# A fused mixer: the second norm one tile later, the widening in tiles two and three of four, and no loops on any engine

**Profile.** One profiled execution on the slowest core, in us unless ns is written; L12 is line 12 of the kernel. 1 busy time (PEld: TensorE's weight loads), 2 busy tenths in 40 slices (PEclk: granted clock), 3 DMA queues, 4 the chain that ended last, 5 costly groups with the idle time before them and its releaser, 6 DMA issues. The chain is left out here.

```text
span 4828.2 us, 121179 instructions
## 1 busy us (share of the span) xinstructions
PE 4325.3 (90%) x39924; PEld 3566.1 (74%) x39924; DVE 3193.5 (66%) x6762; ACT 2149.7 (45%) x5049; POOL 2345.0 (49%) x3277
## 2 busy tenths in 40 slices
PE   5259999999999999999989999999977999989999
PEld 3128777777777777777777777777756888878888
DVE  8456666666666666666666666666644666658888
ACT  3124444434444434444344444344435666655555
POOL 3026666556566656665656665566620000006666
PEclk9569999999999999999999999999988999999999
DMA  8120111111111111111111111111106666643333
GB/s 270 75 78 25 39 42 36 45 35 39 43 35 35 45 36 39 42 37 44 35 40 42 33 36 46 35 39 42 33 29 166 182 183 184 183 131 98 106 105 96
DMA packets 369510, 348.11 MB, mean 72 GB/s; under 512 B 24665, under 2 KB 342937, under 8 KB 359833
## 3 DMA queue, kind: packets, MB, share of 16 engines
q1 hardware_dynamic: 352028, 323.88, 22.6%
q10 hardware_dynamic: 16896, 16.78, 1.0%
HBM read 231.91 MB, written 108.66 MB: 71 GB/s over the span
## 5 line engine op out<-in xcount | busy, mean ns | idle before, releaser
L747 PE MATMUL bank<-w_bc,xnT 128*128 128x512 f32 x3072 | 815.3, 408 | 92.8 <-DVE rot L1189 52.4
L747 PEld LDWEIGHTS bank<-w_bc,xnT 128*128 128x128 f32 x3072 | 567.7, 191 | 238.2 <-issue 122.7
L950 ACT COPY turned_t<-bank 128x512 f32<-128x512 f32 x512 | 300.0, 586 | 947.8 <-PE bank L770 947.8
L1188 DVE TENSOR_TENSOR rot<-bank,par 128x512 f32<-128x512 f32 x512 | 352.2, 688 | 303.8 <-PE bank L747 177.9
L1483 PE MATMUL p_yc<-sig,toep 64*64 64x256 f32 (+14 forms) x16384 | 539.6, 282 | 14.5 <-issue 10.3
L1483 PEld LDWEIGHTS p_yc<-sig,toep 64*64 64x64 f32 x16384 | 476.2, 132 | 90.9 <-issue 44.2
L1077 POOL TENSOR_TENSOR steps<-upto,par 128x512 fp32r<-128x512 f32 x512 | 537.3, 1069 | 0.0
L1086 POOL TENSOR_TENSOR turned_b<-rot 128x512 f32<-128x512 f32 x256 | 325.6, 1272 | 179.6 <-DVE rot L1189 179.6
L1069 POOL TENSOR_TENSOR xnT<-xnT_raw,xnT 128x256 fp32r<-128x256 f32 x128 | 94.5, 739 | 605.8 <-ACT xnT L929 605.8
L1189 DVE TENSOR_TENSOR rot<-bank,par 128x512 f32<-128x512 f32 x512 | 348.0, 680 | 0.0
L1632 POOL MEMSET xT<- 128x258 f32 x1 | 0.3, 314 | 687.1 <-POOLq L1377 687.1
(11 more groups left out here) (259 smaller groups left out, 9701.4 us busy)
## 6 DMA issues: line engine op xcount, KB each, us to landing
toep<-taps_dram SPq DMA_DIRECT2D x256, 260.0 KB, 4.2
el<-el_dram SPq DMA_DIRECT2D x256, 128.0 KB, 3.0
xg<-arg_x SPq DMA_DIRECT2D x32, 512.0 KB, 4.7
xnT_dram<-xt_g ACTq DMA_DIRECT2D x32, 512.0 KB, 4.0
xnT_raw<-xnT_dram SPq DMA_DIRECT2D x128, 128.0 KB, 2.9
x_quad<-arg_x SPq DMA_DIRECT2D x32, 512.0 KB, 4.2
x_dram<-x_quad SPq DMA_DIRECT2D x32, 512.0 KB, 3.2
x0T_dram<-conv SPq DMA_DIRECT2D x32, 512.0 KB, 2.8
```

Source lines behind the costliest of these rows:

```text
L747: last = mm(p_bc[c][:, :], xnT[w.q % 2][p][:, k, :], w_bc[q][:, k, c * 1024 + g * W4:c * 1024 + (g + 1) * W4], start=(n == 0), stop=(n == ...
L950: s_.copy(turned_t[g][c][:, :], p_tr[:, :]).then_inc(s[f"copy_{BC[c]}"], 1)
L1188: v_.tensor_tensor(heads(rot1[c][:, :]), heads(p_bc[c][:, :]), cos, ALU.mult)
```

**Old kernel.**

| what | value |
|---|---|
| time, median of three | 4827.45 us |
| the profiled execution, its own time | 4829.95 us |
| span of that profile | 4828.2 us |
| TensorE matmul busy | 4325.3 us (90%), 39924 instructions |
| VectorE busy | 3193.5 us (66%) |
| GpSimd busy | 2345.0 us (49%) |
| ScalarE busy | 2149.7 us (45%) |
| L866, the widening, matmuls | 1152 of 406 ns, 310.0 us |
| L747, B and C projections, matmuls | 3072 of 408 ns, 815.3 us |

**Computes.**

```python
x = x + mixer(layernorm(x), ...)                 # scan over the tokens
x = x + ffn(layernorm(x), W_r, W_k, W_v, mu_r, mu_k)
# _L0_attn_b_ref on u = layernorm(x):
up = jnp.einsum('bld,de->ble', u, in_w) + in_b   # 256 -> 768 channels: "widen"
up = up.transpose(0, 2, 1)
uc = conv(up, short_w)[..., :L] + short_b        # three taps: "take_up", "taps"
x0, x1, v = uc[:, :D], uc[:, D:2*D], uc[:, 2*D:]
vx = v * x1                                      # "short_filter"
y = irfft(rfft(vx) * rfft(k))                    # long convolution, a later stage
x = x + ((y + vx * filt_bias) * x0) @ out_w + out_b
x = x + ffn(layernorm(x), W_r, W_k, W_v, mu_r, mu_k)
```

**Change tried.** The loops of the sync, scalar, GpSimd and vector engines are replaced by straight-line code for all rounds, and two semaphore increments of GpSimd that nothing waits on (`pool_go`) go. `residual2`, `layer_rstd 2` and `normalised 2` of the first half move from q == 3 to q == 0 of the next round, the second half moves later within q == 0, `x2n_over` moves to the end of q == 0, `x2_hi` and `x2_lo` to the start of q == 1, and the six shares of the widening stand at five places in q == 1 and one in q == 2; their taps follow them. `key` of the first half comes one place later in q == 2, behind `project_out`, and the store of x2 moves from q == 0 to q == 1. The bank table follows. No arithmetic changes.

```diff
-    Y_BANK, OUT_BANK, W_BANK = (1, 0, 1, 1), (1, 0, 1, 1), (0, 1, 1, 0, 1, 0)
+    Y_BANK, OUT_BANK, W_BANK = (1, 0, 1, 1), (1, 0, 1, 1), (1, 0, 1, 1, 0, 1)
     y_use, out_use = [(f"sum_over{q}", "mean_sq", 4, q - 2) for q in range(4)], [(f"project_out{q}", "residual1", 4, q - 2) for q in range(4)]
...
     key_use, r_use, v_use = ([(f"{what}{h}", by, 2, h - 2) for h in range(2)] for what, by in (("key", "relu"), ("receptance", "tanh"), ("value", "gated")))
-    BANK_POST = ((x2n_use[0], w_use[0], y_use[1], w_use[3], out_use[1], w_use[5], xn_use[0], key_use[0], r_use[1], v_use[1]),
-                 (y_use[0], x2n_use[1], out_use[0], w_use[1], w_use[2], w_use[4], y_use[2], xn_use[1], out_use[2], key_use[1], r_use[0], y_use[3], v_use[0], out_use[3]))
+    BANK_POST = ((x2n_use[0], y_use[1], w_use[1], out_use[1], w_use[4], xn_use[0], key_use[0], r_use[1], v_use[1]),
+                 (y_use[0], out_use[0], x2n_use[1], w_use[0], w_use[2], w_use[3], w_use[5], y_use[2], xn_use[1], out_use[2], key_use[1], r_use[0], y_use[3], v_use[0], out_use[3]))
...
-    PEELED, AHEAD = 4, 2
     Place = namedtuple("Place", "n q p")
-    def rounds(eng, body, unrolled=False):
-        def one(n, u):
-            known = isinstance(n, int)
+    def rounds(body):
+        for n in range(QUADS + 2):
             def tile(q, lag, step, *args):
-                if not known or 0 <= QUAD * n + q - lag < TILES:
-                    step(QUAD * n + (q - lag), Place(n + (q - lag) // QUAD, (q - lag) % QUAD, (u + (q - lag) // QUAD) % 2), *args)
+                i = QUAD * n + q - lag
+                if 0 <= i < TILES:
+                    step(i, Place(i // QUAD, i % QUAD, i // QUAD % 2), *args)
             def quad(lag, step, *args):
-                if not known or 0 <= n - lag < QUADS:
-                    step(n - lag, (u - lag) % 2, *args)
+                if 0 <= n - lag < QUADS:
+                    step(n - lag, (n - lag) % 2, *args)
             body(tile, quad, n)
-        if unrolled:
-            for n in range(QUADS + 2):
-                one(n, n % 2)
-            return
-        for n in range(PEELED):
-            one(n, n % 2)
-        with eng.Fori(PEELED // 2, (QUADS - AHEAD) // 2) as g:
-            for u in range(2):
-                one(2 * g + u, u)
-        for n in range(QUADS - AHEAD, QUADS + 2):
-            one(n, n % 2)
...
                     tile(q, 0, load_el)
-                    if q == 0:
-                        quad(2, store_x2)
                     if q == 1:
                         quad(-1, load_par)
+                        quad(2, store_x2)
                         quad(0, load_x)
...
                         quad(2, store_conv)
-            rounds(sp, body)
+            rounds(body)
             for step in ("store_x2", "store_x0", "store_vx"):
...
                     tile(q, 0, project_bc, 0, 0)
+                    if q == 2:
+                        quad(2, widen, 5)
                     if q == 3:
...
                     if q == 1:
-                        quad(2, widen, 2)
+                        quad(2, widen, 0)
                     if q == 2:
...
                     tile(q, 1, gram, 1)
-                    if q == 0:
-                        quad(2, x2n_over)
                     if q == 1:
-                        quad(2, widen, 3)
+                        quad(2, widen, 1)
                     if q == 3:
...
                     tile(q, 0, project_bc, 1, 0)
-                    if q == 0:
-                        quad(2, widen, 0)
                     if q == 1:
-                        quad(2, widen, 4)
-                    if q == 2:
-                        quad(1, key, 0)
+                        quad(2, widen, 2)
                     if q == 3:
...
                     tile(q, 2, project_out, n, q)
+                    if q == 1:
+                        quad(2, widen, 3)
+                    if q == 2:
+                        quad(1, key, 0)
                     tile(q, 1, outputs, 1)
...
                     if q == 0:
-                        quad(2, widen, 1)
+                        quad(2, x2n_over)
                     if q == 1:
-                        quad(2, widen, 5)
+                        quad(2, widen, 4)
                     if q == 2:
...
                     tile(q, 0, decay_logs, 1)
-            rounds(pe, body, unrolled=True)
+            rounds(body)
...
                     tile(q, 0, own_bounds, 0)
+                    if q == 1:
+                        quad(2, x2_hi, 0)
+                        quad(2, x2_hi, 1)
+                    if q == 2:
+                        quad(2, take_up, 5)
                     if q == 3:
...
                     if q == 0:
-                        quad(2, normalised, 2, 1)
+                        quad(2, normalised, 2, 0)
                     if q == 1:
-                        quad(2, take_up, 2)
+                        quad(2, take_up, 0)
                     if q == 2:
...
                     if q == 0:
-                        quad(2, x2_hi, 0)
-                        quad(2, x2_hi, 1)
+                        quad(2, normalised, 2, 1)
+                    if q == 1:
+                        quad(2, take_up, 1)
+                        quad(2, take_up, 2)
+                    tile(q, 0, copy_turned, 0, 1)
                     if q == 1:
                         quad(2, take_up, 3)
-                    if q == 0:
-                        quad(2, take_up, 0)
-                    if q == 1:
-                        quad(2, take_up, 4)
                     if q == 2:
                         quad(1, relu_squared, 0)
-                    tile(q, 0, copy_turned, 0, 1)
                     tile(q, 0, copy_turned, 0, 0)
-                    if q == 0:
-                        quad(2, take_up, 1)
                     if q == 1:
...
                         quad(1, normalised, 1, 1)
-                        quad(2, take_up, 5)
+                        quad(2, take_up, 4)
                     if q == 2:
                         quad(1, relu_squared, 1)
-                    if q == 3:
-                        quad(1, normalised, 2, 0)
-            rounds(act, body)
+            rounds(body)
...
                 wait_for(pool, "receptance", 2 * (n - 1) + 1)
-                pool.sem_inc(s["pool_go"], 1)
                 g_.tensor_tensor(x_before[:, :], x_last[:, :], keep[:, bass.ds(n, 1)].broadcast_to([128, KT]), ALU.mult)
...
                 wait_for(pool, "short_filter", n - 1)
-                pool.sem_inc(s["pool_go"], 1)
                 g_.tensor_tensor(up_kept[:, :, :], up_last[:, :, :], keep[:, bass.ds(n, 1)].unsqueeze(2).broadcast_to([128, 6, 2]), ALU.mult)
...
                     tile(q, 0, masked_steps, 0)
-                    if q == 0:
-                        quad(2, layer_rstd, 2, 1)
                     tile(q, 0, add_turned, 0, 1)
...
                     if q == 0:
+                        quad(2, layer_rstd, 2, 0)
                         quad(2, before_filter)
...
                     tile(q, 0, masked_steps, 1)
+                    if q == 0:
+                        quad(2, layer_rstd, 2, 1)
                     tile(q, 0, add_turned, 1, 0)
...
                         quad(0, layer_rstd, 1, 0)
-                        quad(1, layer_rstd, 2, 0)
-            rounds(pool, body)
+            rounds(body)
...
                     if q == 0:
-                        quad(2, residual2, 1)
+                        quad(2, residual2, 0)
                     if q == 1:
-                        quad(2, taps, 1)
+                        quad(2, x2_lo, 0)
+                        quad(2, x2_lo, 1)
+                    if q == 2:
+                        quad(2, taps, 4)
+                    tile(q, 1, weigh_gram, 0)
                     if q == 2:
                         quad(2, taps, 5)
-                    tile(q, 1, weigh_gram, 0)
                     tile(q, 0, rotate, 1, 1)
...
                     if q == 0:
-                        quad(2, x2_lo, 0)
-                        quad(2, x2_lo, 1)
+                        quad(2, residual2, 1)
                     if q == 1:
-                        quad(2, taps, 2)
+                        quad(2, taps, 0)
                     if q == 2:
...
                     if q == 1:
-                        quad(2, taps, 3)
+                        quad(2, taps, 1)
                     if q == 3:
...
                     tile(q, 0, rotate, 1, 0)
+                    if q == 1:
+                        quad(2, taps, 2)
                     tile(q, 1, carry_state)
...
                     tile(q, 1, take_y, 1)
+                    if q == 1:
+                        quad(2, taps, 3)
                     tile(q, 0, cut_decay, 0)
                     tile(q, 0, gate_values)
-                    if q == 0:
-                        quad(2, taps, 0)
-                    if q == 1:
-                        quad(2, taps, 4)
                     if q == 2:
...
```

(5 more changed lines are left out.)

**Forecast.** The prediction took TensorE to bound the mixer, busy 186 of 200 us. From 4827 us it took 160 (5.0 us x 32 groups) and 15 for loops, giving 4652; it predicted 4655 us, range 4590 to 4765.

**Effect.** Change in run time: -1.3%.

The changed kernel takes 4766.22 us (median of four runs, 4759.47 to 4775.44), against 4828.05 us before in the same comparison: ratio 0.9874, interval 0.9858 to 0.9890. That is 62 us saved where 172 us were forecast, and 1.2 us above the stated range.

A forecast was written before the change was run, and what follows sets the result against it.

The forecast's parts named there:

- TensorE bounds the mixer: In the mixer, TensorE is the limiting engine: busy 186 of 200 us, at a mean granted clock of 0.97.
- the loss sits in the first tile of four: First tile takes 29.6 us, second 23.6; without transposes and widenings 24.3 and 17.2, so the first loses 7.1 us.
- ScalarE's half of the norm at the end of tile four: Second norm's first half, ahead of ScalarE's copies of the scores' turned operands, was claimed to cause the first tile's 7.1 us loss.
- 2.1 us per quad for new waits: Allowance for VectorE's two residuals with moments and six widening shares alternating with taps, leaving 5.0 us x 32 groups = 160 us.
- How far the first tile would shrink: First tile of four, 29.6 us before: two widenings of 1.6 us each leave it, and the group gains 5.0 us.
- The widening in tiles two and three: Six widening shares alternate with the taps over two banks; their new waits fall under the 2.1 us left per group.
- The loops: VectorE's stops at loop turns, 3.1 us each: 41 to 55 us over 13 turns, 15 taken because some overlaps counted waits.
- The strongest way to a slower kernel: VectorE's residuals in tile one and taps in tile two delay rotations; TensorE waits 9 us a group: about 4890 us, slower 0.06.

**Why the prediction was wrong.**

**The main cause of the measured outcome.** The change saves 62 us, and the runs divide this into parts. Straight-line code alone, in the old order, takes 4798.0 us against 4827.1: 29 us. The new order of the steps is worth the other 32 us (4798.0 to 4766.2), or 1.0 us for each of the 32 groups of four tiles (a quad), not the 160 us that were forecast. The traces divide it by place, against the old order without loops: the first tile of four falls from 28.73 to 23.77 us, of which 2.8 us are two shares of the widening that left, so 2.2 us are gained; tiles two and three, which take these shares, lose 1.5 us beyond them. So little is gained in the first tile because the second norm's chain (VectorE's residual and moments, GpSimd's scale, ScalarE's normalisation) was moved from the border of two tiles into tile one, but there it still stands ahead of steps that TensorE waits for. The residual is ahead of the weighing of the scores, and TensorE waits 3.08 us for their bank. ScalarE's normalisation is ahead of the exponentials of the decay, which free the bank of the new state: when the scores alone are put ahead of the residual, TensorE waits 2.97 us for that bank instead and the kernel takes 4823.7 us. With both orders put right, and the norm's second half behind the first copy of turned operands, it takes 4723.8 us.

**That TensorE bounds the mixer and that the loss sits in the first tile of four: right.** TensorE was busy 186 of 200 us before and 188 after. The first tile took 30.21 us in the mean before, the others 23.6 to 24.7.

**That ScalarE's half of the norm at the end of tile four held TensorE up: right, but only for part.** With this one step put behind the copies and nothing else changed the kernel took 4765.3 us, so 62 us or 1.9 us per quad. The prediction gave it the first tile's whole loss of 7.1 us. When that wait was gone, GpSimd took over: its program also stood before the second norm's scale, 3.61 us in the kernel that has no loops either, and TensorE then waited 0.82 us for GpSimd's sums over y and 1.61 us for its masked steps. In programs with a fixed order the longest wait hides the next ones. The first tile still took 28.3 us with loops and 26.6 without.

**The term that failed: 2.1 us per quad for new waits.** The prediction's sum took 7.1 us as lost in the first tile and left 2.1 for new waits, so 5.0 us of gain per quad. Measured beyond the loops it was 1.0 us, so 6.1 of the 7.1 us stayed or came back. The prediction itself put each of VectorE's two half residuals with its moments at 3 us (the first took 3.5), yet gave all new waits together 2.1. In the first tile TensorE now waits 3.08 us, and TensorE then took 2.05 us for eight matmuls of scores, where the same eight of the other group took 1.06 at the tile's start. The granted clock of that stretch was 0.50 over 3.9 us and 0.54 over the next 2.5 us, then 1.00 again. The price of a wait is thus the wait and the slow stretch after it, here 3.1 and 1.4 to 2.8 us, by the starts of the matmuls behind it against those of the kernel with both orders put right, which has no wait there. The prediction counted that price once, on the side of the gain, and gave the new waits none of it. The Trainium skill, "TensorE: Matmul & The Clock Gate", section "Part 1: The HAM clock gate", says that the engine stands at 1.2 GHz by default and that activity releases it to 2.4 GHz. This trace agrees, with 0.50 and 1.00.

**How far the first tile would shrink: overrated.** By the prediction's sum it would take 21.4 us: 29.6, less 3.2 for the two shares of widening, less 5.0. It took 23.77. Even with scores and exponentials put first it took 22.58 us: TensorE then waited 2.54 us in front of the norm's transposes, which close the tile, for the chain through three engines. In the kernel with the scores alone moved, GpSimd gave the scale of the second half 18 us into the tile, and its program had hardly a gap from the start on. The chain should have been followed to its end, on GpSimd too, before its move was priced.

**The widening in tiles two and three: a cost that was seen but not priced.** Tile two rose by 1.95 us and tile three by 2.48 us for one share each, of about 1.4 us, so 0.5 and 1.1 us are waits and what follows them. In tile three the sum over y waits 1.53 us for the taps of the sixth share, since both use one bank, and in 10 of 28 quads a slow stretch follows, so the tile takes 27.3 in place of 25.7 us. With the fifth share's taps put a tile earlier the kernel took 4758.8 us, 7 us less and within the spread, but this wait stayed as it was (38.6 us in 26 quads, 39.8 in the changed kernel), so its price is not shown. With the loops out and only ScalarE's step moved, in the old order of the widening, the kernel took 4732.4 us. So the rest of the change, the widening with its bank table and the residual a tile later, costs 34 us together. The two were not run apart; by the tiles' times the loss lies in tiles two and three, where the widening went.

**The loops: right in kind, half the size.** The prediction took 15 us, on the ground that most of it lay under waits already counted. The run gave 29 us, and with the norm's step added the sum holds (29 and 62, measured 95), so they hardly overlap. At a turn VectorE stood 3.04 us with no work, and TensorE 3.48 us after it. The Trainium skill, "Runtime: NRT & Kernel Launch", section "Instruction fetch mechanics", says that a taken branch to code that isn't held makes the engine wait for its instructions; that agrees with these 3.04 us, though no run here tells the fetch from other work at the turn.

**The strongest way to a slower kernel** that the prediction named was that the two residuals and the taps hold TensorE for 9 us a quad. It came true in kind, but at 3.1 us for the residual and 1.5 us for the taps with their slow stretches, so the kernel stayed faster.

**What to carry to other kernels.**

When engines run fixed programs and a step is moved, follow what stands behind it in every engine's order, and ask for each shared bank who must be done before it is free: moving one blocker uncovers the next, and removing only one of two may even cost time. Try the smallest move first: one step on one engine gave here all that the whole change did. Price a new wait of TensorE with the slow stretch behind it, and not as its length alone.

**What the runs showed of the hardware.**

Waits of the same length do not cost the same. In the changed kernel TensorE waited 3.08 us in the first tile, and the tile took 23.2 us in some quads and 24.6 us in others: of two such tiles one had a granted clock of 0.50 for 3.1 us and then 0.99, the other 0.50 to 0.54 for 6.4 us. With the wait a little further on (2.97 us, before the new state) it took 24.9 us in every quad, with a granted clock of 0.55 over 7.2 us, and the third tile took the slow form of 27.3 us each time. So a quad became 2 us longer with waits of the same total.

Short VectorE instructions were stretched where GpSimd was at work. The addition of the epsilon on 128x2 elements (L1217) took 0.92 us, from 2085.30 to 2086.22 us, and GpSimd's addition beside it ran to 2086.19. In the kernel before all 64 of these instructions took 0.17 us; after the change 60 of 64 took 0.46 to 0.96 us, and each of the 60 ended within 0.03 us of the end of a GpSimd instruction. The residual on 128x512 elements took 1.31 us here, and 0.69 where GpSimd was idle. The Trainium skill, "SBUF — State Buffer", section "Who interferes with whom", says that VectorE and GpSimd share a pair of ports, and that for those instructions of VectorE that take the pair, whoever issues first holds it until its instruction is over. The ends 0.03 us apart agree. VectorE's busy time rose from 3193.5 to 3254.1 us with the same 6762 instructions.
